# Rounding the next activations one SiLU earlier on ScalarE, in a fused decoder layer on one core

## The chip, the core and the metric

One core of a Trainium2 chip runs the whole layer as one program. The metric is the device time of one execution in microseconds, as the median of three runs. The core has a TensorE (PE) for matmuls, a VectorE (DVE), a ScalarE (ACT), a GpSimd (POOL) and a SyncE (SP) that issues the DMAs. Each has a queue of its own that runs in order, and they wait for each other by semaphores.

## The reference

For 16 sequences of 128 tokens with 1024 features:

```
x = layernorm(x + attention(x))            # 16 heads, rope, causal
x = layernorm(x + conv3(x * cosines(ctx))) # 3 taps, each weighted with a cosine similarity
g = silu(bitlinear(x, w_gate))             # 1024 -> 2752
u = bitlinear(x, w_up)                     # 1024 -> 2752
x = layernorm(x + bitlinear(g * u, w_down))# 2752 -> 1024

bitlinear(x, w): x rounded to 255 integer levels a token (scale from its largest value),
                 w rounded to -1, 0, 1 (scale from its mean absolute value), then x @ w.T
```

## The kernel before

The work has two phases. Phase 1 (up to about 824 us) does attention for one sequence a turn, and prepares the feed-forward weights. Phase 2 does convolution, norms and feed-forward, one sequence a turn, 16 turns: `turn2(i, kind)` on each engine, with the kinds first (i = 0), late (1), steady (2 to 13, a hardware loop), tail (14) and last (15). The change is in phase 2 alone.

In turn i, TensorE does the gate and up products of sequence i in six chunks (`CHUNKS`: five of 512 columns and one of 192, L826). After chunk 2 (after chunk 3 in turn 0; `conv_at`) it does the convolution of sequence i + 1 (L612). At the end it does the down projection of sequence i - 1 (L805). The chunks use two pairs of PSUM banks in turn (`w = c % 2`), so that the matmuls of chunk c wait for `pair_free[w]`, which VectorE gives when it has read chunk c - 2.

For each chunk, ScalarE computes the SiLU of the gate half (L1109) and gives `silu_ready`. VectorE then multiplies it with the up half (L1659, called chunk here, in `chunk(c)`), gives `pair_free`, and takes the largest value (L1665, `h_max`). After the last chunk VectorE makes the scale of h (`scale_steps`) and gives `hs_ready`. ScalarE rounds h in four quarters (L1117, an addition of a large number does the rounding), and VectorE makes integers of them (`integers_h`, L1672 and L1675). SyncE transposes them by DMA for the down projection.

In between, turn i prepares sequence i + 1. When the convolution is done VectorE adds the residual (`residual`, L1279) and the sums of the norm, then does chunk 3 and, behind it, the norm and the scale of x (`norm_x`, `scale_x`), which gives `xs_ready` (L1291). ScalarE waits for that in `round_x` and rounds x (L876). VectorE waits for the rounding in `integers_x` (L1298 and L1299), ahead of chunk 5, and SyncE transposes the integers by DMA (L423) for TensorE's next turn. In turn 0 these stand one chunk later on VectorE, and `integers_x` behind chunk 5.

At the end of a turn VectorE also prepares the convolution of sequence i + 2: three times a weighing (`weigh`, L1267) and a low part (`conv_low_part`, L1272), between which ScalarE makes the high parts (`conv_high_part`, L893). Low part kk waits for high part kk, and high part kk waits for low part kk - 1. Then comes chunk 0 of the next turn. The order of all this is written out by hand in each engine's program.

Of the kernel before, what the change touches and what calls it, by code (L numbers as in the profile page):

```python
# [79 lines left out]
def decoder(nc, x, xT_in, ctx, wqT, wkT, wvT, woT, w_ffn, conv_w, cos, sin, causal, ident, out):  # L80
# [4 lines left out]
    with ExitStack() as stack:  # L85
# [55 lines left out]
        def hquarter(a, buf=hbuf):  # L141
            return buf[:, a * (I // 4):(a + 1) * (I // 4)]
# [193 lines left out]
        def conv_at(kind):  # L336

            return 3 if kind == "first" else 2
# [513 lines left out]
        def _(act):  # L852
# [21 lines left out]
            def round_x(n):  # L874
                act.wait_ge(xs_ready, n + 1)
                nc.scalar.activation(xrnd, x2n, ACT.Identity, scale=xscale[:, 0:1], bias=magic[:, 0:1]) \  # L876
                    .then_inc(x_rounded, 1)
# [10 lines left out]
            def conv_high_part(n, kk):  # L888

                act.wait_ge(weighed, n * 3 + (kk + 1))  # L890
                if not (isinstance(n, int) and n == 0 and kk == 0):
                    act.wait_ge(conv_ready, n * 3 + kk)
                nc.scalar.copy(conv_parts[:, kk, 0], convG[:, kk + 1]).then_inc(conv_high, 1)  # L893
# [208 lines left out]
            def turn2(i, kind):  # L1102
                at_conv = conv_at(kind)
                for c, (at, n) in enumerate(CHUNKS):
                    w = c % 2
                    if c == 0:
                        act.wait_ge(xs_moved, i + 1)
                    act.wait_ge(gate_full[w], i * 3 + (1 + c // 2))
                    nc.scalar.activation(silu[:, w, 0:n], ps[:, 2 * w, 0:n], ACT.Silu, scale=xscale[:, 1:2]) \  # L1109
                        .then_inc(silu_ready, 1)  # L1110
                    if kind == "first" and c in (0, 2):
                        conv_high_part(1, 1 + c // 2)
                    if kind != "last" and c == at_conv + 2:
                        round_x(i + 1)
                act.wait_ge(hs_ready, i + 1)
                for a in range(4):
                    nc.scalar.activation(hquarter(a), hquarter(a), ACT.Identity,  # L1117
                                         scale=hscale[:, 0:1], bias=magic[:, 0:1]).then_inc(h_rounded, 1)
                if kind in ("first", "late", "steady"):
                    for kk in range(3):  # L1120
                        conv_high_part(i + 2, kk)
                if kind == "first":
                    act.wait_ge(ctx_loaded, (B - 1) * 32 + 32)
                    act.wait_ge(dots_ready, B - 1)
                    nc.scalar.square(sq[:], ctx9[:]).then_inc(ctx_squared, 1)

            turn2(0, "first")
            turn2(1, "late")
            with act.Fori(2, B - 2) as i:
                turn2(i, "steady")  # L1130
# [793 lines left out]
```

## Time and profile before

| | before |
|---|---|
| three runs | 1356.61, 1359.82, 1360.21 us; median 1359.82 |
| profiled execution | 1360.21 us |
| span in the profile, first to last instruction | 1358.4 us |
| mean granted TensorE clock | 0.994 |
| TensorE busy | 1329.5 us, 98% |
| VectorE busy | 1038.2 us, 76% |
| ScalarE busy | 645.2 us, 47% |
| GpSimd busy | 233.7 us, 17% |

Busy times are sums over the whole span, and say nothing of where an engine waits. The span is 1.8 us shorter than the execution's own time. In the rows, times are microseconds from the start of the span; a number behind an engine and a line names the instruction, and what stands in brackets is the idle time of its engine just before it, with who ended it.

### The profile page before, as it was taken

The numbers are of one execution on the slowest core, as the hardware profiler recorded it, in microseconds if no ns is written. First come the engines' busy times: TensorE is split into PE (matmuls) and PEld (weight loads), VectorE is DVE, ScalarE is ACT, GpSimd is POOL, SyncE is SP. The second block draws the span as 40 slices with busy tenths as digits, with TensorE's granted clock in tenths as the row PEclk, the third lists the DMA queues.
The fourth block names the chain that finished last, engine by engine and source line by source line (L and its number), as shares of the span: only waits on it lengthen the run. The fifth ranks groups of instructions, "written<-read, shape, count | busy, mean of one in ns | idle before, by whom it ended". The sixth has DMA issues, their size and how long they took to land. (4 is left out here: it accounts for less than half of the span.)

```text
span 1358.4 us, 22488 instructions
## 1 busy us (share of the span) xinstructions
PE 1329.5 (98%) x7082; PEld 663.7 (49%) x7082; DVE 1038.2 (76%) x1857; ACT 645.2 (47%) x1241; POOL 233.7 (17%) x271
## 2 busy tenths in 40 slices
PE   8999999999999999999999999899999999999998
PEld 3455545545545545555555554344444444444443
DVE  6999456446588677777777777798888888888875
ACT  6888465465455455445445543333333333333321
POOL 0003122122221221221321230110000000000010
PEclk9999999999999999999999998899999999999999
DMA  9615644535434435435444685354444444444412
GB/s 375 246 43 189 214 143 167 167 126 177 159 116 164 163 114 179 146 121 177 142 131 166 167 248 169 92 119 111 106 106 108 112 106 106 110 112 115 109 45 68
DMA packets 127882, 194.75 MB, mean 143 GB/s; under 512 B 79408, under 2 KB 90848, under 8 KB 127840
## 3 DMA queue, kind: packets, MB, share of 16 engines
q1 hardware_dynamic: 127840, 194.22, 46.8%
q8 instruction: 22, 0.36, 0.1%
q14 instruction: 20, 0.16, 0.0%
HBM read 153.02 MB, written 25.43 MB: 131 GB/s over the span
## 5 line engine op out<-in xcount | busy, mean ns | idle before, releaser
L580 PE MATMUL ps<-weights,xT 128*128 128x512 f16 x2112 | 470.8, 379 | 2.6 <-ACT attn L868 1.1
L580 PEld LDWEIGHTS ps<-weights,xT 128*128 128x128 f16 x2112 | 203.9, 98 | 237.7 <-issue 7.6
L826 PE MATMUL ps<-weights 128*128 128x512 fp8e4 (+1 forms) x1536 | 306.3, 360 | 6.3 <-DVE attn L1659 6.3
L826 PEld LDWEIGHTS ps<-weights 128*128 128x128 bf16 x1536 | 147.5, 98 | 164.3 <-issue 12.2
L580 PE MATMUL ps<-weights 128*128 128x512 f16 x768 | 168.7, 379 | 0.0
L1109 ACT ACTIVATE attn<-ps,xscale 128x512 f32<-128x512 f32 x96 | 61.1, 638 | 201.7 <-PE ps L826 201.6
L805 PE MATMUL ps<-weights 128*128 128x512 fp8e4 x704 | 154.4, 379 | 0.0
L856 ACT COPY attn<-ps 128x512 f32<-128x512 f32 x128 | 68.3, 585 | 156.1 <-PE ps L571 156.1
L924 ACT ACTIVATE attn<-attn,negmax,undo 128x128 f32<-128x128 f32 x256 | 122.7, 482 | 7.4 <-DVE negmax L1350 7.3
L580 PEld LDWEIGHTS ps<-weights 128*128 128x128 f16 x768 | 75.1, 98 | 89.5
L805 PEld LDWEIGHTS ps<-weights 128*128 128x128 bf16 x704 | 68.7, 98 | 79.5
L1786 POOL TENSOR_TENSOR rstd<-rstd,expo 128x1 f32<-128x1 f32 x32 | 17.8, 557 | 442.9 <-DVE rstd L1240 435.2
L893 ACT CAST weights<-weights 128x1024 f16<-128x1024 f32 x48 | 49.9, 1040 | 72.0 <-DVE weights L1272 70.1
L1659 DVE SCALAR_TENSOR_TENSOR attn<-ps,xscale,attn 128x512 f32<-128x512 f32 x96 | 66.3, 691 | 19.1 <-PE ps L826 17.7
L901 ACT ACTIVATE wch<-wch 128x1376 f32<-128x1376 f32 x48 | 64.6, 1345 | 28.7 <-DMA wch<-w_ffn 28.7
L1117 ACT ACTIVATE attn<-attn,magic,hscale 128x688 f32<-128x688 f32 x64 | 56.3, 949 | 38.5 <-DVE hscale L1230 38.5
L1272 DVE TENSOR_TENSOR weights<-weights 128x1024 f16<-128x1024 f32 x48 | 58.7, 1222 | 17.3 <-ACT weights L893 16.9
L1773 POOL TENSOR_TENSOR k<-rope_c,rope_s 128x512 f32<-128x512 f32 x28 | 40.2, 1435 | 183.9 <-issue 104.9
L1336 DVE SCALAR_TENSOR_TENSOR tern<-wch,thr,below 128x1376 fp8e4<-128x1376 f32 x24 | 55.4, 2310 | 17.9 <-ACT below L916 14.7
L1152 DVE SCALAR_TENSOR_TENSOR rope_c<-ps,cosb 128x512 f32<-128x512 f32 x58 | 39.7, 685 | 34.0 <-PE ps L580 28.3
L612 PE MATMUL ps<-weights 128*128 128x512 f16 x288 | 64.8, 379 | 0.0
L1665 DVE TENSOR_REDUCE hmax<-attn 128x1 f32<-128x512 f32 x96 | 60.5, 630 | 3.3
(169 smaller groups left out, 1661.8 us busy)
## 6 DMA issues: line engine op xcount, KB each, us to landing
wch<-w_ffn SPq DMA_DIRECT2D x96, 688.0 KB, 4.3
wch<-sim_scratch SPq DMA_DIRECT2D x96, 128.0 KB
ternary_scratch<-tern SPq DMA_DIRECT2D x48, 172.0 KB, 1.9
ctx<-ctx SPq DMA_DIRECT2D x16, 512.0 KB
wo_raw<-x_scratch SPq DMA_DIRECT2D x16, 512.0 KB, 3.7
x_in<-xT_in SPq DMA_DIRECT2D x15, 512.0 KB, 6.6
weights<-x SPq DMA_DIRECT2D x15, 512.0 KB, 10.4
x_scratch<-weights SPq DMA_DIRECT2D x15, 512.0 KB, 2.9
```

The costliest lines, as they stand in the source:

```text
L580: ins = nc.tensor.matmul(ps[:, bank], partsT[:, a, t], weights[:, t, w, half * HALF:(half + 1) * HALF], start=(t == 0 and a + w == 0), sto ...
L612: ins = nc.tensor.matmul(ps[:, bank + c], convw_parts[:, w, kk], conv_parts[:, kk, a, c * HALF:(c + 1) * HALF], start=(kk == 0 and a + w = ...
L805: ins = nc.tensor.matmul(ps[:, bank + c], tiles[:, t], down8[:, t, c * HALF:(c + 1) * HALF], start=(t == 0), stop=(t == IT - 1))
L826: ins = nc.tensor.matmul(ps[:, 2 * w + a, 0:n], xqT[:, t], w8m[:, t, at:at + n], start=(t == 0), stop=(t == KT - 1))
L856: nc.scalar.copy(dst, ps[:, TR + w].rearrange("p (t n) -> p t n", t=4)).then_inc(tr_free[w], 1)
L901: nc.scalar.activation(wch[:, c % 2], wch[:, c % 2], ACT.Abs, accum_out=abs_part[:, bass.ds(b * SUMS + c, 1)]).then_inc(wch_free[c % 2], 1)
L924: ins = nc.scalar.activation(prob[:, r, t], prob[:, r, t], ACT.Exp, scale=undo[:, 0, 0:1], bias=negmax[:, r, t:t + 1], accum_out=rowsum[:, ...
L1109: nc.scalar.activation(silu[:, w, 0:n], ps[:, 2 * w, 0:n], ACT.Silu, scale=xscale[:, 1:2]) \
L1117: nc.scalar.activation(hquarter(a), hquarter(a), ACT.Identity, scale=hscale[:, 0:1], bias=magic[:, 0:1]).then_inc(h_rounded, 1)
L1272: nc.vector.tensor_tensor(conv_parts[:, kk, 1], convG[:, kk + 1], conv_parts[:, kk, 0], ALU.subtract) \
L1659: nc.vector.scalar_tensor_tensor(out=hbuf[:, at:at + n], in0=ps[:, 2 * w + 1, 0:n], scalar=xscale[:, 2:3], in1=silu[:, w, 0:n], op0=ALU.mu ...
L1665: return st.done(nc.vector.tensor_reduce(hmax[:, c:c + 1], hbuf[:, at:at + n], AX_X, ALU.max, apply_absolute_value=True))
```

## The change

In ScalarE's program of phase 2, the rounding of the next x stands behind the SiLU of chunk `at_conv + 1` in place of `at_conv + 2`. `at_conv` is 2, and 3 in turn 0. So it now stands behind SiLU 3 and ahead of SiLU 4 (in turn 0: behind 4, ahead of 5). Turn 15 has no rounding.

```diff
@@ -1110,7 +1110,7 @@
                         .then_inc(silu_ready, 1)
                     if kind == "first" and c in (0, 2):
                         conv_high_part(1, 1 + c // 2)
-                    if kind != "last" and c == at_conv + 2:
+                    if kind != "last" and c == at_conv + 1:
                         round_x(i + 1)
                 act.wait_ge(hs_ready, i + 1)
                 for a in range(4):
```

On ScalarE, in the loop of turns 2 to 13, the piece of the difference from SiLU 2 to the rounding of h reads as follows. L1109 is the SiLU (128x192 is that of chunk 5), L876 the rounding of x with the register step L875 of its wait, L1117 the rounding of h.

```order
 L1108 REGISTER_ALU
 L1109 ACTIVATE attn<-ps,xscale 128x512 x2
+L875 REGISTER_ALU
+L876 ACTIVATE xT<-weights,magic,xscale 128x1024
 L1108 REGISTER_ALU
 L1109 ACTIVATE attn<-ps,xscale 128x512
-L875 REGISTER_ALU
-L876 ACTIVATE xT<-weights,magic,xscale 128x1024
 L1109 ACTIVATE attn<-ps,xscale 128x192
 L1117 ACTIVATE attn<-attn,magic,hscale 128x688 x4
```

The rounding and its wait now stand in front of one SiLU of 512 columns, that of chunk 4.

On ScalarE, at the end of turn 0, the same names:

```order
 L893 CAST weights<-weights 128x1024
 L1109 ACTIVATE attn<-ps,xscale 128x512 x2
-L1109 ACTIVATE attn<-ps,xscale 128x192
-L876 ACTIVATE xT<-weights,magic,xscale 128x1024
+L876 ACTIVATE xT<-weights,magic,xscale 128x1024
+L1109 ACTIVATE attn<-ps,xscale 128x192
 L1117 ACTIVATE attn<-attn,magic,hscale 128x688 x4
```

There it moved ahead of the SiLU of the last, narrow chunk. The order of instructions on the other four engines is the same before and after.

## Rows read from the trace of the kernel before

**Rows 1.** Busy time and share of TensorE and others, from the page.

```profile
PE 1329.5 (98%) x7082; PEld 663.7 (49%) x7082; DVE 1038.2 (76%) x1857; ACT 645.2 (47%) x1241; POOL 233.7 (17%) x271
```

**Rows 2.** Waits of TensorE: engine, line, waited for, total us, times, longest us.

```profile
PE ps L826 <- DVE attn L1659: 6.3, 1, 6.3
```

**Rows 3.** Chain that ended last, turns 2 to 14: start us, us, what.

```profile
909.24 3.88 PE ps L612 x18
...
941.21 3.88 PE ps L612 x18
...
973.17 3.88 PE ps L612 x18
...
994.78 10.36 PE ps L826 x48
1005.14 3.88 PE ps L612 x18
...
1292.86 3.88 PE ps L612 x18
```

**Rows 4.** Timeline of ScalarE, turn 4: start us, us, engine, line, operation.

```profile
982.28 0.69 ACT L1109 ACTIVATE attn<-ps,xscale 128x512 f32<-128x512 f32 x1 [2.77 <-PE ps L826]
984.61 1.24 ACT L876 ACTIVATE xT<-weights,magic,xscale 128x1024 f32<-128x1024 f32 x1 [1.65 <-DVE xscale L1291]
985.76 0.40 ACT L1109 ACTIVATE attn<-ps,xscale 128x192 f32<-128x192 f32 x1
```

**Rows 5.** Timeline of VectorE, turn 4 and the first half of turn 5.

```profile
984.37 0.21 DVE L1291 TENSOR_SCALAR xscale<-wsc,amax 128x2 f32<-128x2 f32 x1
984.49 0.75 DVE L1659 SCALAR_TENSOR_TENSOR attn<-ps,xscale,attn 128x512 f32<-128x512 f32 x1
985.26 0.69 DVE L1665 TENSOR_REDUCE hmax<-attn 128x1 f32<-128x512 f32 x1
986.05 0.69 DVE L1298 TENSOR_SCALAR rope_c<-xT 128x1024 bf16<-128x1024 f32 x1
...
999.23 1.22 DVE L1272 TENSOR_TENSOR weights<-weights 128x1024 f16<-128x1024 f32 x1 [1.17 <-ACT weights L893]
1000.38 0.74 DVE L1659 SCALAR_TENSOR_TENSOR attn<-ps,xscale,attn 128x512 f32<-128x512 f32 x1
...
1009.07 1.28 DVE L1279 SCALAR_TENSOR_TENSOR weights<-ps,cfit,wo_raw 128x1024 f32<-128x1024 f32 x1 [0.63 <-PE ps L612]
```

**Rows 6.** Timeline of VectorE, chunk 0 of turns 2, 3, 4, 14 and 15.

```profile
904.73 0.75 DVE L1659 SCALAR_TENSOR_TENSOR attn<-ps,xscale,attn 128x512 f32<-128x512 f32 x1
...
936.11 0.74 DVE L1659 SCALAR_TENSOR_TENSOR attn<-ps,xscale,attn 128x512 f32<-128x512 f32 x1
...
968.41 0.74 DVE L1659 SCALAR_TENSOR_TENSOR attn<-ps,xscale,attn 128x512 f32<-128x512 f32 x1
...
1288.09 0.74 DVE L1659 SCALAR_TENSOR_TENSOR attn<-ps,xscale,attn 128x512 f32<-128x512 f32 x1
...
1318.06 0.75 DVE L1659 SCALAR_TENSOR_TENSOR attn<-ps,xscale,attn 128x512 f32<-128x512 f32 x1 [5.14 <-PE ps L826]
```

**Rows 7.** Chain that ended last, turn 1: chunk 0 on VectorE, chunk 2 on TensorE.

```profile
870.93 0.76 DVE attn L1659
...
871.83 5.32 PE ps L826 x16
```

**Rows 8.** Timeline of VectorE, end of turn 0: integers of h.

```profile
858.67 1.81 DVE L1672 TENSOR_SCALAR weights<-attn 128x688 bf16<-128x688 f32 x2 [3.01 <-PE ps L580]
```

**Rows 9.** Transpose of x: its issue by SyncE in turn 4; DMAs by issue, last number us to landing.

```profile
987.37 1.25 SPq L423 DMA_TRANSPOSE weights<-rope_c  x1
...
weights<-rope_c SPq DMA_TRANSPOSE x16, 3.0
```

**Rows 10.** Windows of 2 us: length, TensorE busy us, matmuls, granted clock, DMA share, GB/s.

```profile
726.00:728.00 2.00, 0.88 (x5) 1.00 0.00 0
...
870.00:872.00 2.00, 0.17 (x1) 0.50 0.84 197
```

## The prediction

> **What bounds the kernel now.** I read the page first. TensorE is busy 98% of the span [rows 1], so a time can change only where TensorE waits, or where something new makes it wait. The second view is the waits with TensorE as the waiting engine, and its line on the chunks of phase 2 (L826) has one wait in the whole run, 6.3 us, in turn 1 [rows 2]. The third is the chain that ended last. From turn 2 on it is nothing but matmuls on L826, L612 and L805: three chunks, the convolution, three chunks, the down projection, over and over [rows 3]. One turn, from convolution to convolution, is 1005.14 - 973.17 = 31.97 us. Phase 2 is thus bound by TensorE, and the only question is how much room the other engines have behind it.
>
> The fourth view is the timeline of ScalarE and VectorE in one turn. I took turn 4 (i = 4, whose convolution starts at 973.17). In it ScalarE runs SiLU 4 at 982.28, has nothing to do until the scale of the next x is there, rounds x at 984.61 (1.24 us) and then runs SiLU 5 [rows 4]. VectorE is the engine that makes that scale: L1291 starts at 984.37, and chunk 4 follows on VectorE at 984.49 without a gap, since SiLU 4 was finished long before [rows 5].
>
> Now the room. Chunk 2 of a turn reuses the PSUM banks of chunk 0, so its first matmul waits for VectorE's L1659 on chunk 0. A full chunk takes 10.36 / 3 = 3.45 us, and chunk 2 is the one just ahead of the convolution, so it starts 3.45 us before the L612 row of its turn. VectorE's chunk 0 releases it at its start + 0.75 + 0.14 us; the 0.14 is the step from VectorE's end to TensorE's start at the one wait of this kind (870.93 + 0.76 = 871.69, then 871.83) [rows 7]. With rows 3 and 6:
> - turn 2: chunk 2 starts at 909.24 - 3.45 = 905.79, released at 904.73 + 0.89 = 905.62. Room 0.17 us.
> - turn 3: 937.76 against 937.00. Room 0.76 us.
> - turn 4: 969.72 against 969.30. Room 0.42 us.
> - turn 5: 1001.69 against 1001.27. Room 0.42 us. Turn 14: 1289.41 against 1288.98. Room 0.43 us. The eleven turns 4 to 14 repeat at equal steps, so I take 0.43 for each.
>
> So what looks like an engine with slack (VectorE) is within half a microsecond of stopping TensorE in every turn.
>
> **The change, step by step.** It moves one instruction of ScalarE, the rounding of the next x (L876), one SiLU earlier, in each of the 15 turns that have it. No work is added or removed, and no order changes on another engine. The one new thing is what stands behind the rounding's wait for `xs_ready`: SiLU 4 (SiLU 5 in turn 0), and behind that, VectorE's chunk 4.
>
> 1. Does the rounding itself start earlier? No. It already starts 0.03 us after L1291's 0.21 us end (984.37 + 0.21 = 984.58, then 984.61). What it waits for is made by VectorE ahead of chunk 4, from chunk 3 and the norm of x, none of which needs SiLU 4. So the move does not hurry x.
>
> 2. SiLU 4 moves from 982.28 to the place behind the rounding. SiLU 5 stands there now, 1.15 us after the rounding's start, at 985.76. So SiLU 4 runs 985.76 to 986.45 (0.69 us).
>
> 3. VectorE's chunk 4 starts when SiLU 4 has ended plus a handoff. No row shows this handoff with SiLU 4 as the last to come. The nearest is the rounding itself: it ends at 984.61 + 1.24 = 985.85 and VectorE's L1298, which like chunk 4 has two waits in front of it, starts at 986.05 [rows 4, 5], 0.20 us. The shortest handoff in the rows is the 0.03 us of step 1. I take 0.20, the same pair of engines in the same direction, and keep 0.03 as the low end. Chunk 4 starts at 986.45 + 0.20 = 986.65 in place of 984.49: 2.16 us late.
>
> 4. Behind it the delay shrinks once. L1298 starts at 986.05 now because it waits for the rounding. Without that wait it would follow the reduction ahead of it, which ends at 985.26 + 0.69 = 985.95, with the overlap of 0.09 us that chunk 4 has with L1291 (984.58 against 984.49), so at 985.86. After the change only VectorE itself holds it up, and these 0.19 us come back. Left over: 2.16 - 0.19 = 1.97 us. Ends: 1.80 with the short handoff, 2.16 if nothing comes back. SiLU 5 follows SiLU 4 without a gap and is done by 986.8, before VectorE asks for it.
>
> 5. Then VectorE has work without a break until chunk 0 of the next turn: integers of x, chunk 5, the scale of h, integers of h and the three weighings and low parts for the convolution. The one gap of any size is 1.17 us before the last low part, and ScalarE's high part ended it [rows 5], which itself waits for VectorE's low part before it, so that this gap moves along and gives nothing back. Chunk 0 of the next turn, at 1000.38, becomes 1002.35.
>
> 6. TensorE can take up the room and no more. The stall at chunk 2 of the next turn is 1.97 less the room.
>
> Does the delay add up over the turns? VectorE's residual (L1279) waits for the convolution, and the wait before it is 0.63 us now [rows 5]. It will still be TensorE that ends it: the stalled convolution ends 1.97 - 0.43 = 1.54 us late, VectorE arrives 1.97 late against a gap of 0.63. So VectorE is put back in step with TensorE at each residual, the next turn starts from the same distances, and each pays the same again. The loop residual, rounding, SiLU 4, chunk 4, chunk 0, chunk 2, convolution is what sets a turn: 31.97 + 1.54 = 33.51 us.
>
> **The sum.**
> - Turn 0's rounding: SiLU 5 and VectorE's tail come about a microsecond late. VectorE sits idle 3.01 us until 858.67, waiting for a projection of TensorE [rows 8], and takes the delay up. The wait of 6.3 us in turn 1 starts its chain behind that point. Cost 0; without the cover about 1 us.
> - turn 2 (delay from turn 1): 1.97 - 0.17 = 1.80
> - turn 3: 1.97 - 0.76 = 1.21
> - turns 4 to 14: 11 x (1.97 - 0.43) = 16.94
> - turn 15 (delay from turn 14): VectorE is idle 5.14 us before chunk 0 there, waiting for TensorE [rows 6]. Cost 0.
>
> Together 19.95, say 20 us. Its ends, with 1.80 and 2.16 in place of 1.97 at each of the 13 stalls, are 17.7 and 22.4 us. The profiled execution took 1360.21 us (span 1358.4 and 1.8 around it); 0.4 above the median of 1359.82. It becomes 1380.2, the median 1379.8. I forecast 1380, own range 1376 to 1384: these ends and most of the 3.6 us over which the three runs lie (1356.61 to 1360.21).
>
> What is late elsewhere and does not count: the transpose that brings x to TensorE is issued at 987.37, lands 3.0 us later [rows 9], and with 1.97 more is there at 992.3, before TensorE's next turn at 994.78. If that margin of 2.4 us were gone, TensorE would wait for chunk 0 as well.
>
> **Rivals.**
> - *The clock falls at the new stalls.* After the 6.3 us wait TensorE came back at 1.2 GHz: the window 870 to 872 has a granted clock of 0.50 [rows 10], half of 2.4, and the 16 matmuls of the next chunk took 5.32 us in place of 3.45 [rows 7], 1.87 more. If each of 13 stalls did this, 13 x 1.87 = 24 us would come on top, as the slow matmuls lie on the same loop: 1404 us. Against it: in the window 726 to 728 TensorE was idle 1.12 us and the granted clock stayed at 1.00 [rows 10], and the new stalls are 1.2 to 1.8 us. The Trainium skill ("TensorE: Matmul & The Clock Gate", section "A second HAM failure mode: psum-queue depth-cycling") tells of a kernel whose short idle times between matmul groups, while PSUM banks were cycled, made the clock swing between its two levels; by that rule this rival would be the likely case, and this trace's short idle time at full clock speaks against it. Chance 0.06.
> - *The delay is taken up on VectorE's way to chunk 0; not slower.* The place is the gap of 1.17 us before the last low part, and the room of 0.43 behind it. It decides where less than 0.43 of the 1.97 us reaches chunk 0: then no turn from 4 on stalls, and only turn 2 loses a fraction, some 1360 us. For it: the two together are 1.60 of 1.97. Against it: the chain of handoffs through that gap. If only the gap gave way, 0.80 us would reach chunk 0, and the stalls would be 0.63 + 0.04 + 11 x 0.37 = 4.7 us, 1365 us. Chance 0.07 for the first.
> - *The rounding goes early after all*, since ScalarE reaches its wait sooner: it would need `xs_ready` before 982.28, 2.3 us sooner than it comes. TensorE never waits for x from turn 2 on, so even then the gain is nil: 1360 us. Chance 0.02.
> - *Part of it*: the gap alone gives way, wholly or partly, 1364 to 1374. Chance 0.05.
>
> **Numbers.** Forecast 0.80. A run can be told from no change beyond about 0.3%, 4 us. Slower by more than that: 0.80 + 0.06 + 0.05 = 0.91; within: 0.08; faster: 0.01. The range for 8 in 10 is 1374 to 1386, a little wider than the forecast's own, for a chance of 0.8 that is not all inside it.
>
> **What would show it.** In the changed profile: SiLU 4 starts 1.15 us after the rounding in every turn; chunk 4 on VectorE stands about 2.1 us behind L1291; TensorE on L826 waits for VectorE L1659 fourteen times, about 26 us in total, longest still in turn 1; in the chain, turns of 33.5 us from L612 to L612; granted clock 1.00 throughout these turns. Step 4 or 5 is wrong if chunk 0 is late by less than 1.8 us; step 6 is wrong if the stall is not that delay less the room; the closed loop is wrong if stalls grow or vanish over turns 4 to 14. The forecast falls if TensorE's chunks show no new waits, or if slow matmuls follow them.

## The result and the profile after

The changed kernel takes 1381.75 us (median, 1380.55 to 1383.3), the one before 1360.01 us (1356.61 to 1360.27), each over four runs. The ratio is 1.0167, with a 95% interval of 1.0147 to 1.0185: slower by some 20 to 25 us. That is inside the range of 1374 to 1386.

Page of the changed kernel: its span, and the first line, which answers to [rows 1].

```profile
span 1377.2 us, 22488 instructions
PE 1331.9 (97%) x7082; PEld 663.2 (48%) x7082; DVE 1038.8 (75%) x1857; ACT 642.3 (47%) x1241; POOL 233.2 (17%) x271
```

The instructions are those of before, and the busy times nearly so. TensorE's is 2.4 us higher, of which the account of step 6 below explains 2.1. No instruction was added; what is new is waiting. Waits of TensorE in the changed kernel (engine, line, waited for, total us, times, longest), the answer to [rows 2]:

```profile
PE ps L826 <- DVE attn L1659: 25.2, 14, 6.3
```

One wait has become 14. Where they stand, from the timeline of TensorE in turns 1 to 4 and in turn 14 (start us, us; in brackets the idle time just before, and who ended it):

```profile
869.76 5.30 PE L826 MATMUL ps<-weights 128*128 128x512 fp8e4 x16 [6.30 <-DVE attn L1659]
...
905.34 3.61 PE L826 MATMUL ps<-weights 128*128 128x512 fp8e4 x16 [1.77 <-DVE attn L1659]
...
938.58 3.61 PE L826 MATMUL ps<-weights 128*128 128x512 fp8e4 x16 [1.11 <-DVE attn L1659]
...
972.17 3.61 PE L826 MATMUL ps<-weights 128*128 128x512 fp8e4 x16 [1.46 <-DVE attn L1659]
...
1308.01 3.61 PE L826 MATMUL ps<-weights 128*128 128x512 fp8e4 x16 [1.46 <-DVE attn L1659]
```

Each stands at chunk 2. Turns 4 to 14 all wait 1.45 or 1.46 us. In every one of the thirteen new ones the row takes 3.61 us, so the clock did not fall there; in turn 1 it takes 5.30 us, as before at the lower clock [rows 7]. The cause is in the same kernel's timelines of ScalarE and VectorE in turn 4, which answer to [rows 4, 5]:

```profile
987.22 1.24 ACT L876 ACTIVATE xT<-weights,magic,xscale 128x1024 f32<-128x1024 f32 x1 [5.10 <-DVE xscale L1291]
988.37 0.98 ACT L1109 ACTIVATE attn<-ps,xscale 128x512 f32<-128x512 f32 x2
```

```profile
986.98 0.21 DVE L1291 TENSOR_SCALAR xscale<-wsc,amax 128x2 f32<-128x2 f32 x1
989.15 0.75 DVE L1659 SCALAR_TENSOR_TENSOR attn<-ps,xscale,attn 128x512 f32<-128x512 f32 x1 [1.97 <-ACT attn L1109]
989.94 0.69 DVE L1665 TENSOR_REDUCE hmax<-attn 128x1 f32<-128x512 f32 x1
990.54 0.68 DVE L1298 TENSOR_SCALAR rope_c<-xT 128x1024 bf16<-128x1024 f32 x1
...
1003.72 1.23 DVE L1272 TENSOR_TENSOR weights<-weights 128x1024 f16<-128x1024 f32 x1 [1.17 <-ACT weights L893]
1004.86 0.74 DVE L1659 SCALAR_TENSOR_TENSOR attn<-ps,xscale,attn 128x512 f32<-128x512 f32 x1
```

ScalarE now sits idle 5.10 us in front of the rounding, with SiLU 4 behind it. VectorE, which has just released the rounding, has to wait 1.97 us for SiLU 4 before it can do chunk 4. Then the rest of its turn is shifted as a block, the 1.17 us gap with it.

Last, the chain of the changed kernel in turns 4 and 5, against [rows 3]:

```profile
972.17 3.61 PE ps L826 x16
975.78 3.88 PE ps L612 x18
...
1001.33 1.24 DVE weights L1272
1003.59 1.27 ACT attn L1109 x2
1005.75 3.61 PE ps L826 x16
1009.36 3.88 PE ps L612 x18
```

Before, it ran over matmuls alone. Now it leaves TensorE in every turn, goes through VectorE and ScalarE and comes back at chunk 2. One turn is 1009.36 - 975.78 = 33.58 us, 1.61 more than 31.97: 0.16 more than its wait.

The two profiled spans differ by only 18.8 us. Part of that comes from phase 1, which the change doesn't touch. The first chunk of phase 2, in the profile before and then in the one after:

```profile
823.79 6.54 PE L826 MATMUL ps<-weights 128*128 128x512 fp8e4 x21
```

```profile
821.76 8.43 PE L826 MATMUL ps<-weights 128*128 128x512 fp8e4 x30
```

From there to the end it is 1358.4 - 823.79 = 534.6 us before and 1377.2 - 821.76 = 555.4 us after: 20.8 us more, the number to set beside the sum of 20. Over all profiled runs of this study this first chunk begins between 820.4 and 825.9 us, though the program up to there is the same in each.

### The profile page after: what moved, and what is told of

Its sections match the earlier page's. It is cut to its first block, busy times and chain, and to the rows that moved or that the text cites. A ratio compares the mean times of both kernels' runs of the same rounds, so it can differ in the third digit from the quotient of the medians.

```text
span 1377.2 us, 22488 instructions
## 1 busy us (share of the span) xinstructions
PE 1331.9 (97%) x7082; PEld 663.2 (48%) x7082; DVE 1038.8 (75%) x1857; ACT 642.3 (47%) x1241; POOL 233.2 (17%) x271
## 4 chain that ended last, share of the span: by engine, by line
PE 69%; DVE 16%; issue 8%; ACT 4%; DMA 1%; POOL 1%; DVEq 1%; SPq 0%; ACTq 0%; POOLq 0%
PE ps L580 42%; PE ps L826 10%; PE ps L612 4%; PE ps L571 4%; PE ps L648 3%; DVE attn L1659 3%; DVE weights L1272 2%; PE ps L702 2%; PE ps L680 2%; ACT attn L1109 2%; DVE weights L1672 2%; DVE amax L1228 1%; PE ps L805 1%; ACT weights L893 1%; DVE weights L1675 1%
## 5 line engine op out<-in xcount | busy, mean ns | idle before, releaser
L826 PE MATMUL ps<-weights 128*128 128x512 fp8e4 (+1 forms) x1536 | 308.2, 359 | 25.2 <-DVE attn L1659 25.2
L826 PEld LDWEIGHTS ps<-weights 128*128 128x128 bf16 x1536 | 146.6, 98 | 186.0 <-issue 36.7
L1109 ACT ACTIVATE attn<-ps,xscale 128x512 f32<-128x512 f32 x96 | 58.3, 636 | 157.3 <-PE ps L826 157.2
L1117 ACT ACTIVATE attn<-attn,magic,hscale 128x688 f32<-128x688 f32 x64 | 56.3, 950 | 57.2 <-DVE hscale L1230 57.2
```

The costliest lines, as they stand in the source:

```text
L826: ins = nc.tensor.matmul(ps[:, 2 * w + a, 0:n], xqT[:, t], w8m[:, t, at:at + n], start=(t == 0), stop=(t == KT - 1))
```

## The experiments

Theory A is the prediction's: what the change costs is VectorE's lateness at chunk 0 beyond its room, paid anew each turn. Against it stand that one disturbance keeps itself up over the turns (B), that the changed order on ScalarE costs something whatever VectorE does, and that the clock falls. All runs are compared with the kernel before on the same chip. The expectations already use two corrections that the changed kernel's profile gave: the delay at chunk 0 is 1.88 us and not 1.97 (1.87 when worked out again in the next section), and each wait costs 0.16 us more than its listed idle time. The expectations put the 0.16 down to a pipe that has to be refilled behind the wait; the next section shows where it lies.

**Which turns pay.** Two kernels split the change: in the first only turns 2 to 14 round earlier, in the second only turns 0 and 1.

```diff
-                    if kind != "last" and c == at_conv + 1:
+                    if kind != "last" and c == at_conv + (2 if kind in ("first", "late") else 1):
```

> The earlier rounding in turns 2 to 14 alone; turns 0 and 1 as before. Theory A (each late chunk 0 of VectorE is paid once, at the next turn's chunk 2): no stall in turn 2; turn 3 waits 1.1 us, turns 4 to 14 wait 1.46 us each, and each wait costs 0.16 us more for the refilled matmul pipe: 1.27 + 11 x 1.61 = 19.0 us, some 1379 us. Theory B (the delay of turn 1 starts the slow turns, which then keep themselves up): no stalls, 1360 us. Theory C (something other than the waits of TensorE is slower): the sum of the stalls and the difference in phase 2 would not agree.

Measured 1378.96 us (1378.68 to 1379.24), ratio 1.0142 (1.0125 to 1.0159), 19.5 us above the 1359.46 of before.

```diff
-                    if kind != "last" and c == at_conv + 1:
+                    if kind != "last" and c == at_conv + (1 if kind in ("first", "late") else 2):
```

> The earlier rounding in turns 0 and 1 alone; turns 2 to 14 as before. Theory A: one new wait, in turn 2, of 1.77 us and 0.16 behind it, then turns of 31.97 us from turn 4 on as in the kernel before; turn 0 costs nothing. In all 1.9 us, about 1362 us. Theory B: all later turns are slow too, about 1380 us. If turn 0's rounding costs something, the wait of 6.3 us in turn 1 is longer, by up to 1.1 us.

Measured 1363.31 us in one run. Its wait in turn 2, on TensorE's timeline:

```profile
871.49 4.92 PE L826 MATMUL ps<-weights 128*128 128x512 fp8e4 x16 [6.29 <-DVE attn L1659]
...
907.06 5.30 PE L826 MATMUL ps<-weights 128*128 128x512 fp8e4 x16 [2.14 <-DVE attn L1659]
```

In the first kernel turn 2 has no wait, turn 3 waits 1.11 us and turns 4 to 14 1.45 or 1.46. In the second turn 2 waits and no other does; all its later turns are 31.97 us long. Theory B falls. The two costs, 19.5 us and 3.9 us (2.6 in the repetition below), add up to that of the whole change, 21.7 us by the medians, within what such runs scatter. The wait of turn 1 is 6.29 us as before, so turn 0's rounding is free. But turn 2's wait was longer than expected, and the 16 matmuls behind it took 5.30 us in place of 3.61, the same 5.3 as at the lower clock [rows 7]. This kernel ran again later:

> The same kernel as in the run with the earlier rounding in turns 0 and 1 alone, to see how its wait in turn 2 falls out again. There it was 2.14 us and the 16 matmuls behind it took 5.30 us in place of 3.61. If the clock's fall goes with the length of the wait, a wait of 2.1 us brings it again and one of 1.8 does not; if it is chance, either may come with either. Time 1362 us without the fall, 1363.7 with it.

Measured 1361.91 us (1360.21 to 1364.65), ratio 1.0017 (1.0008 to 1.0026). In this profile the wait was 1.11 us and the clock did not fall. So the question of this run, whether a wait of 2.1 us brings the fall again, stayed unanswered by it:

```profile
872.73 6.53 PE L826 MATMUL ps<-weights 128*128 128x512 fp8e4 x16 [6.29 <-DVE attn L1659]
...
908.88 3.61 PE L826 MATMUL ps<-weights 128*128 128x512 fp8e4 x16 [1.11 <-DVE attn L1659]
```

The two rows of turn 1 tell why its turn 2 differs from run to run. The 16 matmuls behind the 6.3 us wait run at the lower clock for a varying part, 4.92 to 6.53 us, and the slower they are the later TensorE comes to chunk 2 of turn 2. VectorE's room there is what that chunk leaves it. In the four profiles of kernels that round earlier in turn 1, chunk and wait are 4.92 and 2.14, 4.98 and 2.07, 5.30 and 1.77, 6.53 and 1.11. So the room that I read for turn 2 belonged to its one profile (5.32 us). The wait of 2.07 us, in the next kernel below, was followed by 16 matmuls of 3.61 us, though it is only 0.07 us shorter than the one at which the clock fell.

**A smaller delay, with ScalarE's new order kept.** VectorE takes the largest value of h of chunk 3 behind the scale of x.

```diff
                     chunk(c)
-                    s = h_max(c)
+                    if c != 3 or kind not in ("steady", "tail"):
+                        s = h_max(c)
                     if kind != "last" and c == at_conv + 1:
                         norm_x(norms)
                         scale_x()
+                    if c == 3 and kind in ("steady", "tail"):
+                        for late in (3,):
+                            s = h_max(late)
```

> The changed kernel, with the largest value of h of chunk 3 (0.61 us on VectorE) taken behind the scale of x in turns 2 to 14, so that the scale and the rounding come 0.61 us sooner and the hole in VectorE in front of chunk 4 is partly used. ScalarE's order is that of the change. Theory A: chunk 0 is late by 1.88 - 0.61 = 1.27 us, turn 2 waits 1.77, turn 3 waits 0.50, turns 4 to 14 wait 0.84 each, with 0.16 for each: 1.93 + 0.66 + 11 x 1.00 = 13.6 us, 1373.6. Rival (ScalarE's order costs by itself, whatever VectorE does): 1380 us.

Measured 1371.40 us (1368.45 to 1374.02), ratio 1.0080 (1.0058 to 1.0102). Turns 4 to 14 wait 0.73 or 0.74 us, 0.1 less than I said, and last 32.87 us. The scale of x came 0.72 us sooner behind the convolution (10.64 us in place of 11.36), where the expectation had 0.61. The cost went down with VectorE's delay, and ScalarE's order is the same.

**The hole filled.** On top of that, in turns 2 to 13, the first weighing goes there too. Turns 0 and 1 round late, as before.

```diff
+                    if c == 3 and kind == "steady":
+                        s = h_max(c)
+                        weigh(i + 2, 0)
...
-                if more:
+                if more and kind != "steady":
                     weigh(i + 2, 0)
```

> The earlier rounding in turns 2 to 14 alone, and in turns 2 to 13 the hole in VectorE in front of chunk 4 is filled: behind the scale of x come the largest value of h of chunk 3 and the first weighing for the convolution after next, 0.61 and 1.14 us of work that stood elsewhere on the path to chunk 0. Theory A: chunk 0 is late by 1.88 - 0.61 - 1.14 = 0.13 us, less than the room of 0.43 us, so no turn from 4 on stalls: 1360 us, as before, though ScalarE's order is the changed one in these turns. Rival (ScalarE's order costs by itself): 1379 us as with the same turns changed and nothing filled.

Measured 1368.27 us (1366.41 to 1370.63), ratio 1.0063 (1.0047 to 1.0080). This missed: turns 4 to 14 still wait 0.47 or 0.48 us. Its timeline of VectorE shows what I had left out:

```profile
987.95 0.75 DVE L1659 SCALAR_TENSOR_TENSOR attn<-ps,xscale,attn 128x512 f32<-128x512 f32 x1 [0.26 <-ACT attn L1109]
...
992.95 0.52 DVE L1672 TENSOR_SCALAR weights<-attn 128x688 bf16<-128x688 f32 x1 [0.58 <-ACT attn L1117]
993.80 0.52 DVE L1672 TENSOR_SCALAR weights<-attn 128x688 bf16<-128x688 f32 x1 [0.33 <-ACT attn L1117]
```

The hole in front of chunk 4 shrank from 1.97 to 0.26 us, as it should. But in its old place the weighing had covered ScalarE's rounding of h, and without it VectorE waits 0.58 + 0.33 us there. The next kernel puts the second weighing into that place:

```diff
+                if kind == "steady":
+                    weigh(i + 2, 1)
                 integers_h((0, 1))
-                if more:
+                if more and kind != "steady":
                     weigh(i + 2, 1)
```

> As the run that filled the hole in front of chunk 4, whose turns still stalled 0.48 us: there VectorE's tail had a new wait of 0.58 + 0.33 us for ScalarE's rounding of h, which the moved weighing had covered before. Here the second weighing stands in the first one's old place, ahead of the integers of h. Theory A: the 0.91 us of waiting go, chunk 0 is late by no more than the room, no stall in turns 3 to 14, 31.97 us a turn and 1360 us, with ScalarE in the changed order. Rival (the changed order keeps a cost of its own): still some 0.5 us a turn, 1366 to 1368 us.

Measured 1360.14 us (1355.94 to 1362.54), ratio 1.0000 (0.9988 to 1.0013). Its waits of TensorE on L826, and one turn of its chain:

```profile
PE ps L826 <- DVE attn L1659: 6.3, 1, 6.3
```

```profile
972.59 3.88 PE ps L612 x18
...
994.20 10.36 PE ps L826 x48
1004.56 3.88 PE ps L612 x18
```

No wait is left in turns 2 to 14, a turn is 1004.56 - 972.59 = 31.97 us, and the rounding stands ahead of SiLU 4 as in the changed kernel. So ScalarE's order shows no cost of its own: no wait, the old length of a turn, and a ratio within 0.13% of 1. The cost of the change in these turns is the hole that it leaves in VectorE.

**VectorE late without the change.** These start from the kernel before. VectorE gets idle work behind the scale of x in turns 2 to 14, of three sizes.

```diff
                     if kind != "last" and c == at_conv + 1:
                         norm_x(norms)
                         scale_x()
+                        if kind in ("steady", "tail"):
+                            nc.vector.tensor_reduce(hmax[:, 6:7], hbuf[:, 0:1536], AX_X, ALU.max, apply_absolute_value=True)
```

> The kernel before, ScalarE untouched; VectorE takes a largest value over 1536 columns more behind the scale of x in turns 2 to 14 (1.67 us). Theory A (VectorE's lateness is all there is to it, and the order on ScalarE is only what causes it): chunk 0 is 1.48 us late; turn 3 waits 0.71, turns 4 to 14 wait 1.05 each, with 0.16 each: 0.87 + 11 x 1.21 = 14.2 us, 1374 us. Rival (ScalarE's order costs by itself): less than that, down to 1360.

Measured 1372.37 us (1372.09 to 1373.61), ratio 1.0108 (1.0093 to 1.0124), 14.2 us more, as expected. Turns 4 to 14 wait 1.05 or 1.06 us and last 33.18.

> The kernel before, ScalarE untouched; VectorE takes a largest value over 512 columns once more behind the scale of x in turns 2 to 14 (0.61 us). Theory A: 0.19 us of it vanish in the wait for the rounding, chunk 0 is 0.42 us late, just inside the room of 0.43 us of turns 4 to 14: no stall or one of at most 0.1 us a turn, 1360 us. Rival (no room at all, every 0.1 us of VectorE is paid): 0.61 x 12 = 7 us more.

Measured 1358.37 us, one run, against 1358.21. No wait shows in turns 3 to 14, but a turn lasts 32.12 us, not 31.97:

```profile
969.86 3.88 PE ps L612 x18
...
991.47 10.51 PE ps L826 x48
1001.98 3.02 PE ps L612 x14
```

The three chunks take 10.51 us in place of 10.36 [rows 3]. VectorE's release comes 0.15 us after chunk 2 could have started. No idle time is listed, since the matmul before is still running then: one lasts 0.38 us, and in an unbroken stream the next starts 0.22 us behind it. The expectation had this delay just inside the room; the next section shows why it is not.

> The kernel before, ScalarE untouched; VectorE takes largest values over 2048 and 1024 columns more behind the scale of x in turns 2 to 14 (3.37 us). Chunk 0 is 3.18 us late; turn 3 waits 2.4, turns 4 to 14 wait 2.75 each. Theory A without a fall of the clock: 2.57 + 11 x 2.91 = 34.6 us, 1395 us, granted clock 1.00 in these turns. With the clock at its lower level behind each wait: at least 1.87 us more each, 12 x 1.87 = 22 us, 1417 us or more.

Measured 1401.20 us, one run, 43.0 us more than 1358.21. The waits are those of theory A, 2.44 in turn 3 and 2.71 or 2.72 behind. The clock fell behind some of the waits and not behind others. Two of them on TensorE's timeline, and windows of 2 us over the chunk behind each (length, TensorE busy, matmuls, granted clock, DMA share, GB/s):

```profile
1009.96 3.61 PE L826 MATMUL ps<-weights 128*128 128x512 fp8e4 x16 [2.72 <-DVE attn L1659]
...
1044.80 5.30 PE L826 MATMUL ps<-weights 128*128 128x512 fp8e4 x16 [2.71 <-DVE attn L1659]
```

```profile
1010.00:1012.00 2.00, 2.00 (x10) 1.00 0.81 203
...
1046.00:1048.00 2.00, 2.00 (x6) 0.50 0.71 197
```

In 5 of the 12 turns TensorE came back at 1.2 GHz and chunk 2 took 5.30 us, in 7 it took 3.61. The sum is 32.3 us of waits, 12 x 0.16 = 1.9 for the 0.16 us at each and 5 x 1.69 = 8.5 for the clock, 42.7 of the measured 43.0.

**The same reading, used on the one wait of the kernel before.** [Rows 2] has 6.3 us in turn 1, ended by VectorE's chunk 0. Ahead of that chunk stand three low parts, each waiting for a high part of ScalarE. Two weighings can go into VectorE's idle 3.01 us [rows 8], and the low and high parts behind chunk 0.

```diff
# VectorE, end of turn 0, ahead of the wait for the projection
+                    weigh(2, 1)
+                    weigh(2, 2)
...
# VectorE, turn 1
                 chunk(0)
+                if kind == "late":
+                    conv_low_part(2, 0)
                 h_max(0)
+                if kind == "late":
+                    conv_low_part(2, 1)
+                    chunk(1)
+                    conv_low_part(2, 2)
...
# ScalarE: one high part at the end of turn 0, and in turn 1 behind SiLU 0 and 1
+                    if kind == "late" and c < 2:
+                        conv_high_part(2, 1 + c)
```

> The kernel before with the same reading used on the one wait that it has, 6.3 us in turn 1, which VectorE's chunk 0 ends. The weighings for the convolution of sequence 2 go ahead of VectorE's wait for the last output projection in turn 0, and two high parts and all low parts of that convolution go behind chunk 0 in turn 1. Expected: chunk 0 of turn 1 ends by about 864, before chunk 2 asks for it at 865.5; the convolution then waits about 1 us for its last low part; the clock stays at 1.00 there. Gain 6.3 + 1.87 - 1 = 7 us, 1353 us. Rival (the convolution now waits for what chunk 0 waited for, with the chain of high and low parts as long as before): it waits 2.5 us or more and the gain is 3 to 4 us. Rival: no gain, since the turn's other work on VectorE ends late and turn 2 stalls in its place: 1360.

Measured 1355.54 us (1352.26 to 1359.13), ratio 0.9982 (0.9972 to 0.9991): 2.7 us faster than 1358.21, by the medians. The 6.3 us are gone, and the clock stays up. TensorE waits in other places for VectorE:

```profile
872.70 3.61 PE L826 MATMUL ps<-weights 128*128 128x512 fp8e4 x16 [1.13 <-DVE attn L1661]
878.24 1.48 PE L826 MATMUL ps<-weights 128*128 128x192 fp8e4 x16 [1.93 <-DVE attn L1661]
...
897.68 3.61 PE L826 MATMUL ps<-weights 128*128 128x512 fp8e4 x16 [1.56 <-DVE attn L1661]
```

The expected gain was 7 us, and most of it did not come. The convolution does not wait; the mechanism is nearest to the second rival, in which VectorE's own work ends late and turn 2 waits in its place, though something of the gain is left. A second attempt takes work out of VectorE's turn 1.

```diff
# VectorE and ScalarE: squares and norms of the last context in turn 0, behind chunk 3
+                    if kind == "first" and c == 3:
+                        turn(B - 1, 3, False, False)
...
# VectorE, in the wait for GpSimd's power, turn 1
+                    for work in meanwhile:
+                        work()
```

> The first attempt on turn 1 gained 2.7 us, and TensorE then waited three times, 1.13, 1.93 and 1.56 us, each time for VectorE, which has no gap left but 0.57, 0.50, 0.66 and 1.17 us. Here the sum of squares of the context goes into an idle stretch of VectorE in turn 0 (1.14 us), and two gaps are filled with the largest value of chunk 1 and with chunk 2. VectorE's bound: 1.14 + 0.50 + 0.66 = 2.3 us less up to chunk 0 of turn 2. Expected 2 us faster than the first attempt, 1353.5 us, with fewer or shorter waits in turns 1 and 2. Rival (the matmul side or the rounding on ScalarE takes over as the bound): no faster than 1355.5.

Measured 1355.95 us (1354.35 to 1357.18), ratio 0.9972 (0.9961 to 0.9983) against 1359.28: no clear gain over the first, where 2 us were expected. The waits are 0.91, 1.78 and 2.62 us. Its timeline of VectorE shows two new costs, and that of GpSimd the cause of the first:

```profile
859.40 3.45 DVE L1682 TENSOR_SCALAR weights<-weights 128x688 bf16<-128x688 bf16 x2
863.74 0.59 DVE L1682 TENSOR_SCALAR weights<-weights 128x688 bf16<-128x688 bf16 x2
...
889.98 1.23 DVE L1270 SCALAR_TENSOR_TENSOR weights<-wo_raw,wch 128x1024 f32<-128x1024 f32 x1 [1.02 <-DMA wo_raw<-x_scratch]
```

```profile
859.15 1.11 POOL L1822 COPY weights<-weights 128x1024 f32<-128x1024 f32 x1 [0.15 <-POOL q L1816]
860.23 2.42 POOL L1858 TENSOR_TENSOR sq<-ctx 128x1024 f32<-128x1024 f32 x1
```

In the kernel before, the pair that stands at 859.40 here ran beside the copy alone:

```profile
860.51 1.30 DVE L1675 TENSOR_SCALAR weights<-weights 128x688 bf16<-128x688 bf16 x2
```

So such a pair takes 3.45 us beside GpSimd's copy and multiplication, 1.30 beside the copy, and 0.59 us alone. The new cost is the 2.15 us between the first two. By having the norms early, GpSimd started its 2.42 us multiplication right behind the copy, on top of VectorE's integers. The Trainium skill ("SBUF — State Buffer", section "Summary: rules for kernel authors") says that of a VectorE and a GpSimd instruction that need the shared port the second one to start blocks until the first is through; the trace agrees: the pair ends at 862.85, just behind the multiplication's 862.65, and takes 3.45 us against 0.59. The other cost, 1.02 us, is a load of x that now comes too late for the earlier weighing.

## Why the prediction was right, point by point, and where it was not

- **The path.** Right in each station: the wait of 1.97 us before chunk 4, the 1.17 us gap that moves along, the stall at chunk 2, turns 0 and 15 free, 14 waits of 25.2 us in all (said: about 26). The kernel with the hole in VectorE filled has no wait in turns 2 to 14 and a ratio of 1.0000 (0.9988 to 1.0013). So nothing else of the change costs a time that could be seen there.
- **Step 3, the handoff.** Mis-sized. SiLU 4 starts at 988.37 and takes 0.67 us, and chunk 4 starts at 989.15, 0.12 us behind its end, where I took 0.20 from a step into L1298. Chunk 4 stands 2.17 us behind L1291, and stood 0.12 behind it [rows 5]: 2.05 late, not 2.16.
- **Step 4.** Right: L1298 follows the reduction by 0.60 us, where it was 0.79, so 0.19 come back. From L1291 to chunk 0 of the next turn it is now 1004.86 - 986.98 = 17.88 us, and was 16.01: late by 1.87, where I said 1.97, inside the ends of 1.80 and 2.16.
- **Step 6, the stall as delay less room.** The mechanism is right, and the room was read 0.16 us too large. I took the start of the convolution from the chain [rows 3], whose row begins only where the matmul before it ends. TensorE's own timeline of the kernel before has chunk 2 of turn 4, which waits for nothing, and the convolution:

```profile
969.56 3.62 PE L826 MATMUL ps<-weights 128*128 128x512 fp8e4 x16
973.01 4.05 PE L612 MATMUL ps<-weights 128*128 128x512 f16 x18
```

And that of the changed kernel, behind the wait that starts chunk 2 at 972.17:

```profile
975.62 4.05 PE L612 MATMUL ps<-weights 128*128 128x512 f16 x18
```

From the first matmul of chunk 2 to the convolution it is 3.45 us in both, so the matmuls behind a wait are no slower. 3.61 or 3.62 us is the same chunk counted to the end of its last matmul, with or without a wait ahead. Before, chunk 2 started at 969.56 and not 969.72. Its room was 969.56 - 969.30 = 0.26 us and not 0.42. A turn pays the delay less that room, 1.87 - 0.26 = 1.61 us, as measured. The profile lists only 1.45, since it counts idle time from the end of the last matmul, and in an unbroken stream the next one starts 0.16 us before that end. That the listed wait also equals 1.87 - 0.43 is the same 0.16 on both sides; the error of step 6 was to take this wait for the cost. The 13 overlaps lost, 2.1 us, are most of the 2.4 us by which TensorE's busy time rose.
- **The sum.** By terms: turn 2 costs 1.81 us, turn 3 1.27 and turns 4 to 14 1.61 each, 20.8 together, where I had 1.80, 1.21 and 1.54, 19.95. The profiles' phase 2 has 20.8 more, the medians 21.7. The delay was 0.10 too large and the room 0.16 too large, over 13 turns -1.3 and +2.1 us. These two faults partly cancelled, and 1380 came nearer than its terms deserved.
- **The closed loop.** Right: equal waits in turns 4 to 14, and each turn pays for its own delay only. The idle work on VectorE gives the same law without any change on ScalarE. With idle work of three sizes and with the change itself, chunk 0 comes 0.41, 1.47, 1.87 and 3.13 us later behind L1291 than the 16.01 us of before, and a turn costs 0.15, 1.21, 1.61 and 2.87 us more (the last in turns at full clock). Each is the delay less 0.26 us.
- **The room of turn 2.** There was none in that profile: chunk 2 starts at 909.07 - 3.45 = 905.62, together with the release, and the turn already lasts 909.07 - 876.99 = 32.08 us by TensorE's timeline, 0.11 more than the others. The room also varies with how much of turn 1's chunk 2 runs at the lower clock. The wait came out right (1.77 against 1.80) because the two profiles had nearly the same chunk, 5.32 and 5.30 us.
- **The clock rival.** It did not come at any of the 13 waits of the changed kernel. Yet 0.06 was perhaps low: after one wait of 2.14 us it came, and at waits of 2.44 to 2.72 in 5 turns of 12. After one of 2.07 us (the kernel with the smaller delay) and one of 2.62 us (the second kernel with turn 1 rearranged) it did not. The Trainium skill ("TensorE: Matmul & The Clock Gate", section "A second HAM failure mode: psum-queue depth-cycling") tells of a kernel in which short idle times between matmul groups made the clock swing between its levels. The 13 waits of the change, 1.11 to 1.77 us, do not show it; the same chunk with waits of 2.44 to 2.72 us does. The price per fall was 1.69 us (5.30 against 3.61). My 1.87 set 5.32, counted to the end of the last matmul, against 3.45, counted from start to start, and was too large by the same 0.16.

What stays open: what decides whether a wait of 2.1 to 2.7 us is followed by the lower clock, and where the 5 us come from over which phase 1 ends in runs of the same program.

## What to carry to other kernels

An engine busy 76% of the time can stand a quarter of a microsecond from stopping the bound engine in every turn. So for each buffer that is handed back, work out room: when the bound engine could start, less when the release comes. Read that start from the bound engine's own timeline, since a row of the chain begins only where the piece before it ends. When a waiting instruction is moved forward on an in-order queue, what counts is what stands behind it and who needs that, above all if its releaser does: here VectorE released ScalarE and then waited for the instruction behind the one it had released. And before filling a hole with work from elsewhere, look at what that work was covering in its old place.

A small gain was there: turn 1 rearranged is 0.1 to 0.3% faster than the kernel before (0.9982, interval 0.9972 to 0.9991). The second attempt has 0.9972 (0.9961 to 0.9983), and the runs don't tell the two apart.

## What the runs showed of the hardware that I had not expected

- A matmul of 512 columns lasts 0.38 us in these traces, and in an unbroken stream the next starts 0.22 us behind it (3.45 us for 16), so two overlap by 0.16. A stream that has to wait loses this overlap on top of the idle time that is listed: 1.45 listed, 1.61 paid. In one kernel 0.15 us a turn were lost where no idle time is listed at all (10.51 against 10.36 us for 48 matmuls).
- From the end of a ScalarE instruction to the start of VectorE's that waited for it, it was 0.12 us, and 0.20 at another instruction of the same two engines.
- Waits of equal length (2.71 and 2.72 us) were followed by a chunk at full speed (3.61 us) in seven turns and by a slow one (5.30 us) in four. A wait of 2.44 us was followed by a slow one too, and so was one of 2.14 us. Waits of 2.07 and 2.62 us were not.
- A pair of VectorE instructions took 3.45 us beside GpSimd's copy and multiplication, 1.30 beside the copy and 0.59 alone.
